# Normalisation of cached attention probabilities moved from VectorE to ScalarE, one head behind the exponential

### Which function is being tuned?

```python
q, k, v = heads(x @ Wq.T), heads(x @ Wk.T), heads(x @ Wv.T)
q, k = rope(rmsnorm(q, q_norm_w), pos), rope(rmsnorm(k, k_norm_w), pos)
k_all = concat([k_cache[block_table], k], axis=1)      # 512 cached + 32 fresh
v_all = concat([v_cache[block_table], v], axis=1)
scores = einsum('bqhd,bkhd->bhqk', q, k_all) * SCALE
scores = where(valid, scores, -1e30)                   # only the cached keys are masked
probs = softmax(scores)
o = einsum('bhqk,bkhd->bqhd', probs, v_all)
x = x + o @ Wo.T
out = x + einsum('bct,bcd->bdt', x, weights[condition])
```

### Which lines change?

VectorE no longer multiplies the cached probabilities of a unit by the reciprocal of their sum. ScalarE does it, in place as before, with a Copy whose scale is one number per partition. In its step u it does so for unit u-1, right behind the exponential of u, after waiting for that unit's reciprocal, which stays on VectorE. The semaphore that lets the transposes start is now counted by ScalarE.

```diff
@@ ScalarE, step u, behind the exponential of u
+                x = u.back(1)
+                if x.within(UNITS):
+                    part = prob[:, quad2(x), head(x), 0:CACHED]
+                    wait(act, rec_done, x.n(1))
+                    nc.scalar.activation(part, part, ACT.Copy, scale=rtotal[:, quad2(x), head(x):head(x) + 1]).then_inc(pn_done, 1)
@@ VectorE, step u, with w = u.back(3)
-                if w.within(UNITS):
-                    part = prob[:, quad2(w), head(w), 0:CACHED]
-                    wait(dve, rec_done, w.n(1))
-                    nc.vector.tensor_scalar(part, part, rtotal[:, quad2(w), head(w):head(w) + 1], 1.0, ALU.mult, ALU.mult).then_inc(pn_done, 1)
```

### Where does the old version spend its time?

How to read it: one execution, slowest core, us unless ns; L and a number is a source line. 1 busy time by engine, 2 the same in 40 slices (tenths; PEclk the granted TensorE clock), 3 DMA queues, 4 the chain that set the end, 5 groups by cost and what they waited for, 6 DMA issues and landing times. The chain is left out here.

```text
span 1213.6 us, 27530 instructions
## 1 busy us (share of the span) xinstructions
PE 1118.9 (92%) x7440; PEld 997.3 (82%) x7440; DVE 1031.6 (85%) x2274; ACT 572.6 (47%) x1241; POOL 661.3 (54%) x727
## 2 busy tenths in 40 slices
PE   7988999999779989999899999999999899999998
PEld 5866888888679888888888888888888888888885
DVE  6399988888799999999999999999999997455455
ACT  4344555555445655565655555555556565000000
POOL 0277988889846656565566665566565562000000
PEclk9999999999989999999999999999999999999999
DMA  6655343332556867868777786777868671555331
GB/s 233 218 159 155 114 145 124 117 117 84 165 184 228 269 233 259 270 227 269 224 262 258 234 279 229 258 241 251 277 215 274 225 239 62 165 156 156 111 97 69
DMA packets 197561, 238.19 MB, mean 196 GB/s; under 512 B 18323, under 2 KB 162195, under 8 KB 196116
## 3 DMA queue, kind: packets, MB, share of 16 engines
q1 hardware_dynamic: 177554, 170.51, 44.0%
q0 software_dynamic: 18432, 67.12, 15.9%
q10 hardware_dynamic: 1538, 0.13, 0.1%
HBM read 197.84 MB, written 39.85 MB: 196 GB/s over the span
## 5 line engine op out<-in xcount | busy, mean ns | idle before, releaser
L739 ACT ACTIVATE prob<-score,nbias,q_scale 128x544 f32<-128x544 f32 x256 | 215.4, 842 | 289.4 <-DVE nbias L873 289.4
L710 PE MATMUL outT<-pT,v_raw 128*128 128x128 f32 x2048 | 270.6, 275 | 0.3 <-DMA v_raw<-in_v_c,row_now 0.3
L710 PEld LDWEIGHTS outT<-pT,v_raw 128*128 128x128 f32 x2048 | 248.7, 192 | 0.8 <-DMA v_raw<-in_v_c,row_now 0.8
L845 DVE TENSOR_TENSOR k_lo<-k_raw,k_hi 128x544 fp32r<-128x544 f32 x256 | 236.6, 924 | 1.0
L768 POOL TENSOR_SCALAR k_hi<-k_raw 128x544 fp32r<-128x544 f32 x256 | 223.0, 881 | 15.5 <-PE scores L686 9.4
L693 PE MATMUL probsT<-ident,prob 128*128 128x128 f32 x1024 | 158.7, 278 | 59.7 <-ACT pT L729 59.3
L860 DVE CUSTOM_DVE_ANT_0 score<-scores,mask 128x544 f32<-128x544 f32 x256 | 182.8, 714 | 8.1 <-DVE mask L855 6.7
L693 PEld LDWEIGHTS probsT<-ident,prob 128*128 128x128 f32 x1024 | 112.1, 141 | 86.0 <-issue 52.0
L684 PE MATMUL scores<-k_hi,q_hi 128*128 128x272 f32 x512 | 170.2, 332 | 9.5 <-DVE q_lo L832 4.7
L165 POOL DMA_INDIRECT v_raw<-in_v_c,row_now x128 | 154.2, 1205 | 37.7 <-issue 25.7
L461 POOL TENSOR_TENSOR o_raw<-o_raw,v_raw 128x256 f32<-128x256 f32 x160 | 142.5, 911 | 28.2 <-ACT o_raw L419 27.6
(11 more groups left out here) (106 smaller groups left out, 1987.6 us busy)
## 6 DMA issues: line engine op xcount, KB each, us to landing
k_raw<-in_kT SPq DMA_DIRECT2D x512, 128.0 KB
kq_fresh<-o_raw SPq DMA_DIRECT2D x80, 256.0 KB, 2.3
q_raw<-kq_fresh SPq DMA_DIRECT2D x32, 512.0 KB
heads_out<-o_out SPq DMA_DIRECT2D x32, 384.0 KB
o_raw<-heads_out SPq DMA_DIRECT2D x6, 2048.0 KB, 9.4
wo_raw<-in_w_all SPq DMA_DIRECT2D x11, 1024.0 KB, 5.6
wo_raw<-in_woT SPq DMA_DIRECT2D x8, 1024.0 KB, 11.6
v_fresh_all<-o_raw SPq DMA_DIRECT2D x16, 256.0 KB, 2.5
```

What stands on the lines that cost most here:

```text
L710: mm = nc.tensor.matmul(out, v_raw[:, par, c, hd], pT[:, w.slot(2), c * P:(c + 1) * P], start=(head(w) == 0 and c == 0), stop=False, skip_ ...
L739: nc.scalar.activation(prob[:, quad2(u), head(u), :], score[:, u.slot(2), :], ACT.Exp, bias=nbias[:, u.slot(NS):u.slot(NS) + 1], scale=q_s ...
L845: nc.vector.tensor_tensor(k_lo[:, p4, :].rearrange("p (n c) -> p n c", c=PSIZE), k_raw[:, par, :, h * PSIZE:(h + 1) * PSIZE], k_hi[:, p4, ...
```

### What were the times without the change?

| | before |
|---|---|
| time, median of 3 runs | 1217.2 us (1216.67 to 1217.29) |
| profiled execution, its own time | 1215.53 us |
| its span | 1213.6 us |
| TensorE busy | 1118.9 us (92%) |
| VectorE busy | 1031.6 us (85%) |
| ScalarE busy | 572.6 us (47%) |
| GpSimd busy | 661.3 us (54%) |
| DMA | 238.19 MB, 196 GB/s over the span |
| mean granted clock of TensorE | 0.991 |

### What happened to the run time?

The edit saved 6.3% of the run time.

| | before | after |
|---|---|---|
| time, median | 1217.24 us (1216.67 to 1217.68, 4 runs) | 1140.51 us (1137.96 to 1142.14, 4 runs) |
| ratio, 95% interval | | 0.9368 [0.935, 0.9386] |
| span of the profiled execution | 1213.6 us | 1140.2 us |
| TensorE busy | 1118.9 us (92%) | 1099.0 us (96%) |
| VectorE busy | 1031.6 us (85%) | 889.4 us (78%) |

What follows compares the result with a forecast made beforehand. VectorE bounds the attention stage at 2.58 us busy per 2.68 us unit; afterwards TensorE's 2.44 us plus some kept waits makes 2.51 us, saving 0.17 x 256 = 43 us. Predicted: 1,174 us, range 1,154 to 1,206.

Steps and rivals of the forecast that it cites:

- The direction: Attention stage: VectorE is the limit at 2.58 us a unit, falling to about 2.02; faster at 0.88.
- The cost on ScalarE: ScalarE's added 128x512 pass: 0.64 us like the cast, at most 0.84; ScalarE then at 2.2 us a unit (2.4 at the bound).
- The strongest case on the other side: ScalarE's pT copy comes behind the normalisation, TensorE's 58 us wait grows by 0.1 us per unit: 1,240 us; slower 0.08.
- The floor under TensorE: Attention stage: TensorE's 2.44 us a unit is the next limit, so at most 0.24 us x 256 = 61 us comes back.
- The waits that were kept: TensorE keeps some waits, for fuller ScalarE emptying the transposed bank and VectorE's query-split steps: 2.51 us a unit.

### Why the prediction had the direction and missed the size

**The main cause.** Before the change VectorE set the pace of the attention stage, busy for 2.59 of the 2.683 us that a unit took (a unit is one batch row with one key head, and there are 256). The change takes a pass of 0.56 us per unit from it, and the unit falls to 2.383 us, where TensorE stops it. That is 0.300 us x 256 units = 76.8 us of the 76.7 us measured (1217.2 to 1140.5 us). Two runs show it. With the pass left out on every engine the kernel took 1138.4 us, as with the pass on ScalarE. With ScalarE normalising and a pass of the same size put back on VectorE it took 1242.8 us, and nothing of the gain remained. It is VectorE's load that counts, not where in the order the normalisation runs.

**The direction, right.** The prediction read VectorE as the limit, and the waits of ScalarE and TensorE as its echo. It put VectorE at 2.02 us a unit after the change, and 342.27 us / 167.9 units = 2.04 us was measured. In the trace after, ScalarE's wait for nbias, the bias of the exponential that VectorE makes, is down from 283 to 55 us, and VectorE waits for TensorE's scores instead (54 us).

**The cost on ScalarE, right.** It was put at 0.64 to 0.84 us for the pass and 2.2 us for ScalarE's unit. It is 0.709 us, and 365.6 us / 167.9 units = 2.18 us. The Trainium skill, ScalarE: Activation LUTs, section "What ACT_TABLE_LOAD costs", gives 186 ns + 0.833 ns a column for an ACTIVATE and 93 ns for each pointer operand; an estimate by it for 512 columns and one pointer is 706 ns, and the trace agrees. The strongest case on the other side, that ScalarE's copy of the transposed bank would come too late behind the new pass, did not happen: TensorE's wait for that copy went from 58 us to 0.4 us.

**The floor under TensorE, the first step that failed.** The prediction took TensorE's busy time per unit before, 2.44 us, as the least that a unit can take, and so 61 us as the most that the change can bring. Busy time, from 500 to 900 us, of PE, PEld, DVE, ACT and POOL, in the kernel before:

```profile
500.00:900.00 400.00, 363.80 (x3019) 348.00 (x3017) 385.89 (x988) 233.97 (x540) 247.52 (x280) 1.00 0.75 252
```
and after:
```profile
500.00:900.00 400.00, 395.86 (x3399) 392.21 (x3397) 342.27 (x948) 365.56 (x778) 257.30 (x316) 1.00 0.83 282
```

TensorE's instructions are the same in both, yet its busy time per unit is 363.80 / 149.1 = 2.44 us before and 395.86 / 167.9 = 2.36 us after. Records of matmuls overlap: a value product lasts some 0.27 us, yet eight in a row take 1.06 us, so the next starts about 0.11 us behind it. A probable reason for the difference, which no run isolated, is that where TensorE stops to wait, the last record counts to its end. Whatever the reason, the busy time of this stalling stream was no floor. The trace before held a better one: the weight loads (second column) took 348.00 / 149.1 = 2.33 us a unit before and 392.21 / 167.9 = 2.34 us after. Units in which TensorE did not wait agree, from the first score product of a unit to that of the next. A plain one, in the kernel before (start, length):

```profile
743.61 0.37 PE L684 MATMUL scores<-k_hi,q_hi 128*128 128x272 f32 x1
...
745.74 0.37 PE L684 MATMUL scores<-k_hi,q_hi 128*128 128x272 f32 x1
```
and in the kernel after four units in a row: with the one more transpose that a quad (four units) adds, with the quad's eight more matmul records, one that waits for value rows, and a plain one:
```profile
703.54 0.37 PE L684 MATMUL scores<-k_hi,q_hi 128*128 128x272 f32 x1
...
705.72 0.37 PE L684 MATMUL scores<-k_hi,q_hi 128*128 128x272 f32 x1
...
708.70 0.37 PE L684 MATMUL scores<-k_hi,q_hi 128*128 128x272 f32 x1
...
710.59 0.97 PEld L710 LDWEIGHTS outT<-pT,v_raw 128*128 128x128 f32 x8 [0.69 <-DMA v_raw<-in_v_c,row_now]
...
711.51 0.37 PE L684 MATMUL scores<-k_hi,q_hi 128*128 128x272 f32 x1
...
713.60 0.38 PE L684 MATMUL scores<-k_hi,q_hi 128*128 128x272 f32 x1
```

A plain unit takes 2.13 us before the change already and 2.09 us after it, one with the transpose 2.18 us and one with the eight records 2.98 us: (2 x 2.09 + 2.18 + 2.98) / 4 = 2.34 us, as the weight loads say. The Trainium skill, Perfetto Trace Analysis, section "Identifying the Most-Contended Engine", says that matmul busy time is no good measure of how close TensorE is to its limit, and that the busy share of the weight loads is one of the two to use; the trace agrees, 2.33 us against the 2.38 us that a unit then took.

**The waits that were kept, the second.** On top of its 2.44 us the prediction left 0.07 us a unit for waits on a fuller ScalarE and in VectorE's heavy steps, and came to 2.51 us. TensorE kept almost none: it was busy for 395.9 of 400 us, and a unit took 2.383 us, 0.02 us above its busy time of 2.36 us. The prediction had itself called these waits an echo of VectorE's lateness, and then priced them as if they would outlive it. Together the two steps, 0.08 us and 0.05 us, are 0.13 us a unit, 33 us: 1,174 in place of 1,140.5 us.

**What sets the pace after.** TensorE, by the trace and by a run: with VectorE's pass for the low part of the keys cut from 544 to 32 columns the kernel took 1134.3 us, only 0.5% less, with TensorE busy for 399.4 of 400 us. What TensorE still waited for in the kernel after was mostly the landing of gathered value rows, 6.7 of 400 us. But the next limit is near. With one of the three score products left out, and nothing else, the kernel took 1142.0 us, no less: in one unit of eight VectorE's pass for the low keys met three passes of GpSimd in a row and took up to 2.4 us in place of 0.73. With the product left out and that pass at 32 columns, it took 1108.2 us. That run relieves VectorE of the pass's own work as well as of most of the collision, so it shows that VectorE with GpSimd is the next limit, and not what the collision alone costs.

### What carries over to other kernels?

Where several engines are nearly full, price a move by the busy time per unit of work that the fullest one loses, down to the next engine's floor, and take TensorE's floor from a stretch in which it does not wait, or from its weight loads, not from its modelled busy time. Waits that are an echo of the limit go when the limit goes. When a cut on the engine that sets the pace brings nothing, look for an instruction on another engine that became longer, before dropping the theory: two cuts made together tell a second limit from a wrong first one.

### What did the runs show of the hardware?

A VectorE subtraction with both inputs in SBUF (128x544) took 0.73 us alone and 2.38 us where GpSimd ran three passes on SBUF in a row; it ended 0.59 us after the last of them, and its record, which began 0.16 us ahead of the first, counts the wait as busy time. The same subtraction on 32 columns, 0.19 us in the median, took up to 1.87 us. The Trainium skill, SBUF — State Buffer, section "Who interferes with whom", says that a VectorE instruction with two SBUF inputs contends with a GpSimd instruction that reads SBUF, and that the port pair which the two engines share is an exclusive lock. The trace agrees that VectorE is blocked and not slowed; it adds that a run of GpSimd passes kept VectorE out for all of it. Why GpSimd's first pass went ahead of a VectorE record that began earlier is not shown: VectorE's instruction before it ran until 728.99 us, and a gather on GpSimd until 729.04 us.
